# An attention stage and a LoRA FFN stage made one stage, with the LoRA prologue placed in the last attention steps

### What is the reference?

```python
def _gla(x, Wq, Wk, Wv, Wo, Wg, bg, Wog):
    q = (x @ Wq).reshape(B, S, H, DK)
    k = (x @ Wk).reshape(B, S, H, DK) * DK ** (-0.5)
    v = (x @ Wv).reshape(B, S, H, DV)
    alpha = jax.nn.sigmoid((x @ Wg + bg) / GATE_NORM)
    def step(state, inp):
        qt, kt, vt, at = inp
        state = at[..., None, None] * state + kt[..., None] * vt[:, :, None, :]
        out_t = jnp.einsum('bhk,bhkv->bhv', qt, state)
        return (state, out_t)
    ...
    og = jax.nn.sigmoid(x @ Wog)
    return out * og @ Wo

def _mole(x, W, b, A, Bm, Rw):
    gates = jax.nn.softmax(jnp.einsum('bsd,de->bse', x, Rw), axis=-1)
    base = jnp.einsum('bsd,dh->bsh', x, W) + b
    z = jnp.einsum('bsd,edr->ebsr', x, A)
    zg = z * jnp.transpose(gates, (2, 0, 1))[..., None]
    lora = jnp.einsum('ebsr,erh->bsh', zg, Bm)
    return base + SCALING * lora
...
h = _layernorm(x, axis=-1) * (1 + ca) + sa
x = x + ga * _L1_attn_ref(h, ...)
h = _layernorm(x, axis=-1) * (1 + cb) + sb
x = x + gb * _L1_ffn_ref(h, ...)      # _mole, relu, _mole
return x
```

### What does the change do?

The two stages become one function with one set of engine programs and no barrier between them; the LoRA part is unrolled. The LoRA tiles are views of attention buffers that are no longer in use (the stacks lie in `wide` and `og` of slot 0, the hidden layer in `qT`, the second norm output in `htok`). The norms of sequences 0 and 1 for the FFN run in attention steps 6 and 7; the flip of sequence 0, its router product and its router run in step 7, and layer 1 of sequence 0 before the last state product. The clearing of the stacks moves to GpSimd, in step 7 behind the gate of sequence 6, and the first router waits for it. The apply of the norm and the rounding of h move from VectorE to ScalarE. In each LoRA turn the flip and the modulations of the next sequence stand between the parts of layer 1. Each bank has a home, and each use waits for the one that held it before.

```diff
-        lora_ffn(nc, r, psum, out)
+        attention_lora(nc, r, psum, out)
 
...
         rstd_ready, neg_ready, shift_ready, normed = sem("att_rstd_ready"), sem("att_neg_ready"), sem("att_shift_ready"), sem("att_normed")
+        def flat(ap):
+            return ap.rearrange("p a n -> p (a n)")
+
+        def tokens(ap):
+            return ap.rearrange("p (t n) -> p t n", t=T)
+
+        out = [tokens(r["norm_out"][0][:, :]), htok[0][:, :, :]]
...
-                    uses += [("flip", b + 1, 0)] * (n and b + 1 >= SLOTS) + [("og", b, 0), ("og", b, 1)]
+                    uses += [("flip", b + 1, 0)] * (b + 1 >= SLOTS) + [("og", b, 0), ("og", b, 1)]
...
-                    uses += [("cross", b - 1, 0), ("cross", b - 1, 1)] * p + [("alpha", b + 1, 0)] * n
+                    uses += [("cross", b - 1, 0), ("cross", b - 1, 1)] * p + [("alpha", b + 1, 0)] * n + [("down", 0, 0)] * (b == LAST)
...
                     uses.append(("inside", b, 0))
+                    if b == LAST:
+                        uses.append(("ranks", 0, 0))
                 if k == 6 and p:
                     uses.append(("y", b - 1, 0))
-                if k == 7:
+                if k == 7 and n:
                     uses += [("state", b, 0), ("state", b, 1), ("inside", b, 1)]
...
+            uses = [(("flip", B + 1, 0), 0)] + hidden(0) + [(("state", LAST, 0), 6), (("state", LAST, 1), 7), (("inside", LAST, 1), 0), (("down", 1, 0), 1)]
+            uses += ends(0) + [(("cross", LAST, 0), 6), (("cross", LAST, 1), 7), (("ranks", 1, 0), 0)]
+            for b in range(1, B):
+                uses += turn(b)
+            return uses + [(("ranks", LAST, 1), hid_home[B % 2])]
...
-                assert USES[self.made] == use, (USES[self.made], use)
+                assert USES[self.made][0] == use, (USES[self.made], use)
+                held = [was for was, home in USES[:self.made] if home == HOME[use]]
                 self.made += 1
-                if AT[use] >= RING:
-                    what, b, k = USES[AT[use] - RING]
+                if held:
+                    what, b, k = held[-1]
                     signal, count = {
                         "flip": (h_high, b - 1), "alpha": (start_ready, b + 1), "v": (v_ready, 2 * b + k + 1),
                         "q": (q_ready, b * NH + k + 1), "decay": (decay_ready, b * NH + k + 1),
@@ -1262,12 +1328,23 @@
                         "htok": (htok_ready, b + 1), "total": (total_ready, b + 1), "wide": (wide_ready, 2 * b + k + 1),
                         "inside": (inner_ready, 2 * b + k + 1), "state": (state_ready, 3 * b + (2 if k == 0 else 3)),
                         "cross": (outer_ready, 2 * b + k + 1), "y": (added, b + 1),
+                        "down": (zg_ready[0], b + 1), "ranks": (zT_ready[k % 2], b + 1), "hid": (hid_ready, b * KH + k + 1),
+                        "e": (scaled, 2 * b + k + 1),
...
+                def route(b, k):
+
+                    s = b % 2
+                    if b == 0 and k == 0:
+                        dve.wait_ge(gated, LAST)
+                        dve.wait_ge(stack_set, 4)
+                    dve.wait_ge(ring_mm, full("e", b, 1) if k else full("down", b, 0))
...
+                    dve.tensor_copy(parts[:, :, 0:3:2, 0:ER].bitcast(F32R), over(zg[k][s], 2, [P, T, 2, ER])).then_inc(z_high[k], 1)
+                    dve.wait_ge(z_high[k], b + 1)
+                    dve.tensor_tensor(parts[:, :, 1, 0:ER], zg[k][s], parts[:, :, 0, 0:ER], ALU.subtract).then_inc(z_low[k], 1)
...
@@ -1361,13 +1480,29 @@
                             across(b - 1)
                         if k == 4 and b + 1 < B:
                             cumulate(b + 1)
-                        if k == 5 and b + 2 < B:
+                        if k == 5 and b < LAST:
                             moments(b + 2)
+                        if k == 6 and b == LAST - 1:
+                            moments(B + 1)
+                        if k == 4 and b == LAST:
+                            route(0, 0)
                         if k == 7 and b:
                             add(b - 1)
-                states(B - 1)
-                across(B - 1)
-                add(B - 1)
+                states(LAST)
+                moments(B + 2)
+                route(1, 0)
+                across(LAST)
+                for b in range(1, B):
+                    route(b - 1, 1)
+                    if b == 1:
+                        add(LAST)
+                    if b + 2 < B:
+                        moments(B + b + 2)
+                    if b + 1 < B:
+                        route(b + 1, 0)
+                    scale(b - 1)
+                route(LAST, 1)
+                scale(LAST)
...
+                def clear_stack():
+                    pool.wait_ge(outer_ready, 2 * LAST)
+                    pool.wait_ge(gated, LAST)
+                    for k in range(2):
+                        for s in slots:
+                            pool.memset(stack[k][s], 0.0).then_inc(stack_cleared, 1)
+                    pool.wait_ge(stack_cleared, 4)
+                    for k in range(2):
+                        for s in slots:
+                            ones = stack[k][s].rearrange("p t (q n) -> p t q n", q=3)[:, :, 0:3:2, ER:ER + 1]
+                            pool.memset(ones, 1.0).then_inc(stack_set, 1)
+
...
                         decay_v(b, k)
-                        if k == 0 and SLOTS <= b + 1 < B:
+                        if k == 0 and SLOTS <= b + 1:
                             low_h(b + 1)
                         if k == 1:
                             gain(b)
@@ -1447,27 +1601,70 @@
                             gate(b - 1)
                         if k == 6 and b + 1 < B:
                             low_cum(b + 1)
-                        if k == 7 and b + 2 < B:
+                        if k == 5 and b == LAST:
+                            clear_stack()
+                        if k == 7 and b < LAST:
                             rescale(b + 2)
-                join(B - 1)
-                gate(B - 1)
+                        if k == 7 and b == LAST - 1:
+                            rescale(B + 1)
+                low_h(B + 1)
+                rescale(B + 2)
+                join(LAST)
+                gate(LAST)
+                for b in range(1, B):
+                    if b + 1 < B:
+                        low_h(B + b + 1)
+                    if b + 2 < B:
+                        rescale(B + b + 2)
+                    finish(b - 1)
+                finish(LAST)
+
+            @block.sync
+            def _(sp):
+                for b in range(B):
+                    sp.wait_ge(res_ready, b + 1)
+                    sp.dma_start(out_ap[b].rearrange("(t p) n -> p t n", p=P), res[b % 2]).then_inc(stored[b % 2], 16)
+                for s in slots:
+                    sp.wait_ge(stored[s], 16 * (B // 2))
 
...
+                        act.wait_ge(ring_mm, full("flip", b - 2, 0))
+                    elif b > SLOTS:
                         act.wait_ge(ring_mm, full("flip", b - 1, 0))
+                    dst = out[s if b >= B else 0]
                     for t in range(T):
-                        ins = act.activation(out[:, t, :], r["x"][:, b, t, :], ACT.Identity, scale=rstd[s][:, t:t + 1], bias=shift[s][:, t:t + 1])
+                        ins = act.activation(dst[:, t, :], x_tile(b, t), ACT.Identity, scale=rstd[s][:, t:t + 1], bias=shift[s][:, t:t + 1])
                     ins.then_inc(normed, 1)
 
+                def bring_full(b):
+                    act.wait_ge(ring_mm, full("flip", b, 0))
+                    modulate(act, r, hT[b % 2][:, :], bank("flip", b, 0)[:, :], 1, 2 * (b >= B), b % B).then_inc(h_ready, 1)
+
+                def bring_high(b):
...
@@ -1542,7 +1739,7 @@
                     n, p = b + 1 < B, b > 0
                     if p:
                         keep_inner(b - 1, 1)
-                    if n and b + 1 >= SLOTS:
+                    if b + 1 >= SLOTS:
                         bring_h(b + 1)
                     out_gates(b)
                     rest(b)
@@ -1551,14 +1748,43 @@
                         values(b + 1)
                         for k in range(4):
                             query(b + 1, k)
+                    if b == LAST:
+                        normalise(B + 1)
+                        exps(0, 0)
                     keep_inner(b, 0)
+                    if b == LAST:
+                        ranks(0, 0)
                     if n:
                         keep_cum(b + 1)
                         for k in range(4, NH):
                             query(b + 1, k)
+                    if b < LAST:
+                        normalise(b + 2)
+                bring_h(B + 1)
+                for m in range(KH):
+                    relu(0, m)
+                keep_inner(LAST, 1)
+                exps(1, 0)
+                normalise(B + 2)
+                ranks(1, 0)
+                for b in range(1, B):
+                    more = b + 1 < B
```

(180 more changed lines are left out.)

312 lines of the change are left out of this document (38 added, 274 removed).

### Where does the old version spend its time?

One profiled execution on the slowest core, in us unless ns is written; L12 is line 12 of the kernel. 1 busy time (PEld: TensorE's weight loads), 2 busy tenths in 40 slices (PEclk: granted clock), 3 DMA queues, 4 the chain that ended last, 5 costly groups with the idle time before them and its releaser, 6 DMA issues. The chain is left out here.

```text
span 601.3 us, 10256 instructions
## 1 busy us (share of the span) xinstructions
PE 535.4 (89%) x3740; PEld 440.3 (73%) x3740; DVE 407.5 (68%) x1059; ACT 329.7 (55%) x587; POOL 190.0 (32%) x237
## 2 busy tenths in 40 slices
PE   5489999899989999899999999999998629999993
PEld 3468767776767788697888888888887517888873
DVE  5896968796686857476968677776959253567632
ACT  4878777766667886566555445555541013443440
POOL 3412220240020021133646372735535221233211
PEclk9789999999999999899999999999999768999997
DMA  8400000000040000000000000000000000000101
GB/s 315 113 1 2 1 0 1 1 2 0 1 145 26 1 1 1 1 2 1 1 1 3 1 1 1 3 1 1 2 0 3 1 0 0 20 17 19 35 19 35
DMA packets 10657, 11.68 MB, mean 19 GB/s; under 512 B 720, under 2 KB 9360, under 8 KB 10352
## 3 DMA queue, kind: packets, MB, share of 16 engines
q1 hardware_dynamic: 9552, 10.50, 5.2%
q10 hardware_dynamic: 1056, 0.52, 0.3%
HBM read 8.92 MB, written 2.10 MB: 18 GB/s over the span
## 5 line engine op out<-in xcount | busy, mean ns | idle before, releaser
L1063 PE MATMUL bank<-ffn_g_hi,w_hi 128*128 128x512 f32 x288 | 116.8, 406 | 0.1
L1064 PE MATMUL bank<-ffn_g_lo,w_hi 128*128 128x512 f32 x288 | 114.0, 396 | 0.0
L1310 DVE TENSOR_TENSOR_SCAN att_decay<-bank,norm_out 128x512 f32<-128x512 f32 x64 | 77.6, 1214 | 34.0 <-PE bank L1616 34.0
L612 DVE TENSOR_TENSOR ffn_g_lo<-ffn_full,ffn_g_hi 128x512 fp32r<-128x512 f32 x96 | 67.2, 700 | 28.7 <-ACT ffn_full L851 27.4
L1624 PEld LDWEIGHTS bank<-att_qT,h_full 128*128 128x128 f32 x512 | 66.0, 191 | 5.6 <-issue 2.0
L1624 PE MATMUL bank<-att_qT,h_full 128*128 128x128 f32 x512 | 68.0, 276 | 0.6 <-DVE att_state L1334 0.6
L1063 PEld LDWEIGHTS bank<-ffn_g_hi,w_hi 128*128 128x128 f32 x288 | 54.3, 189 | 13.9 <-DVE ffn_g_lo L612 2.2
L1064 PEld LDWEIGHTS bank<-ffn_g_lo,w_hi 128*128 128x128 f32 x288 | 54.3, 188 | 11.7
L1504 ACT COPY att_qT<-bank 128x512 f32<-128x512 f32 x64 | 37.4, 588 | 44.5 <-PE bank L170 41.1
L851 ACT ACTIVATE ffn_full<-bank,cols 128x512 f32<-128x512 f32 x64 | 44.6, 697 | 26.8 <-PE bank L1064 22.0
L1318 DVE TENSOR_TENSOR att_prob<-bank,att_decay 128x512 f32<-128x512 f32 x64 | 42.8, 668 | 22.1 <-issue 20.7
(11 more groups left out here) (226 smaller groups left out, 1241.1 us busy)
## 6 DMA issues: line engine op xcount, KB each, us to landing
w_raw<-in_w_all SPq DMA_DIRECT2D x2, 1152.0 KB, 9.4
out<-lora_res SPq DMA_DIRECT2D x8, 256.0 KB, 2.3
x<-in_x SPq DMA_DIRECT2D x3, 512.0 KB, 11.8
stage<-in_sel SPq DMA_DIRECT2D x1, 640.0 KB, 7.5
v_raw<-in_v_all SPq DMA_DIRECT2D x1, 576.0 KB, 5.9
x<-in_x ACTq DMA_DIRECT2D x2, 256.0 KB, 3.3
w_raw<-in_w_all SPq DMA_DIRECT2D x1, 512.0 KB, 4.8
gain_attn<-in_WqT SPq DMA_DIRECT2D x1, 512.0 KB, 3.2
```

The costliest lines, as they stand in the source:

```text
L612: dve.tensor_tensor(lo, full[j % 4][:, :], hi.bitcast(F32), ALU.subtract).then_inc(low, 1)
L1063: pe.matmul(acc, w[0], x[0], start=start, stop=False)
L1064: return pe.matmul(acc, w[0], x[1], start=False, stop=stop)
L1310: dve.tensor_tensor_scan(decay[at % ND][:, :], bank("decay", b, k)[:, :], ident4[:, :], 0.0, ALU.mult, ALU.add).then_inc(decay_ready, 1)
```

### What were the times without the change?

| what | before |
|---|---|
| median of 3 runs | 605.44 us |
| the profiled execution's own time | 603.37 us |
| its span in the profile | 601.3 us |
| mean granted TensorE clock | 0.962 |
| TensorE (PE) busy | 535.4 us, 89% |
| VectorE (DVE) busy | 407.5 us, 68% |
| ScalarE (ACT) busy | 329.7 us, 55% |
| GpSimd (POOL) busy | 190.0 us, 32% |

### Did it help?

Change in run time: -3.3%.

| | before | after |
|---|---|---|
| median | 606.07 us (604.17 to 607.41, 4 runs) | 586.17 us (585.22 to 587.22, 4 runs) |
| ratio | | 0.9674 (95%: 0.9642 to 0.9707) |
| profiled execution, its own time | 603.37 us | 587.22 us |
| span in the profile | 601.3 us | 585.4 us |
| mean granted TensorE clock | 0.962 | 0.969 |

The change saved 19.9 us. It is inside the range on record (583 to 598), and 4.0 us faster than the likeliest value.

The account below looks back on a forecast made before the run. TensorE was taken to bound both stages and starve between them; 23.6 us that could go, less 4.7 and 3.7 for the pause, zero for steady steps, left 15.2 us saved: 590.2 us, range 583 to 598 for 8 in 10.

Parts of the forecast that it names:

- The size of what could go: Stretch between attention and steady LoRA: of 37.4 us, all but projection (2.0) and one LoRA sequence (11.8), at most 23.6, can go.
- The pause in the last attention step: First router waits for GpSimd's gate and memsets, delaying the last heads: minus 4.7 us, and 3.7 for half clock.
- The charge for the clock: After some 7 us idle in the last attention step, TensorE comes back at half clock: 3.7 us charged.
- The steady turns: Steady LoRA steps: lost wait for the modulated input set against added ScalarE work among the relus, counted as zero.
- The rival that ended on the slow side: First LoRA sequence's layers at half clock (about 10 us), seven steps 1 us longer each: 607 us; no separate chance given.

### Why the prediction came out right, and where its terms missed

**The main cause.** The forecast was that the two stages' seam starves TensorE and that running the first LoRA sequence there shortens the kernel. That holds: the median fell from 606.07 to 586.17 us (ratio 0.9674, 0.9642 to 0.9707). Counted from the first decay scan, the stretch up to the LoRA turn of sequence 2 (a turn is one pass of the LoRA pipeline, one for each sequence) shrank by 17.1 us and five steady turns by 2.6 us. Before, TensorE waited 5.35 us for the last gates and 8.96 us from the last output projection to the first LoRA flip (a transpose on TensorE); after, it has one wait of 7.09 us. The mechanism was right; the likeliest value, 590.2 us, was 4.0 us too high, because two terms were too large and one was put at nothing.

**Two causes at the seam, of which the larger is not the overlap.** With the single stage and early norms kept, but every LoRA product placed behind the last output projection, the kernel took 592.21 us (588.13 to 592.57), against 605.42 us for the kernel before beside it. So 13.2 us come without any overlap: from the start of the projection to the flip 3.6 us passed instead of 12.5, which is 9.0 us of barrier, norms and memsets gone from TensorE's path, 2.6 us are shorter turns and 3.0 us a shorter LoRA prologue, less 1.6 us for an output projection that ran at half clock there. Of the 9.0 us the barrier itself can have been only a small part, by the trace of before: VectorE added attention's last output for 0.7 us, stood idle for 0.98 us at the barrier, and then 5.4 us went to norms and 1.8 us to memsets. No run takes the barrier out alone. The overlap adds 6.0 us of time (6.7 us up to the turn of sequence 2 in the traces). The prediction did not separate the two; it took the whole stretch as one.

**The size of what could go.** The prediction allowed 23.6 us for the stretch: 37.4 less 2.0 for the projection and at most 11.8 for one LoRA sequence. Measured are 17.1 us as the kernel stands, and 17.1 + 5.5 = 22.6 with the first LoRA buffer cleared early, which still leaves TensorE a wait of 3.41 us. So that term was near. The 1.0 us between 23.6 and 22.6 is as much as the last attention step grew: its sixth head's scan starts 12.7 us after its first scan (464.54 - 451.89) instead of 11.7 (459.85 - 448.18). That growth comes from the flip and the down product of sequence 0 (the product that makes its LoRA ranks), which now stand in that step; with all LoRA products behind the projection it was 11.7 again (462.45 - 450.78).

**The pause in the last attention step.** The prediction saw that the first router stands in VectorE's stream behind GpSimd's gate and memsets, and charged 4.7 us for the later return of TensorE and 3.7 us, without a working, for the half clock behind it. Both are there and both were too large. With the first stack (the cleared buffer that the router writes) placed in another free buffer and cleared one step earlier, the kernel took 580.49 us (577.63 to 582.48), 5.7 us less. The rows split it: 3.7 us of later resumption, and 1.9 us of clock, as the same products from the flip to the end of the projection took 5.40 us when they began at granted clock 0.50 and 3.55 us at 1.00. Counted from the sixth head's scan, TensorE comes back after 4.96 us in the kernel before, 9.00 in the kernel after and 5.32 with the stack cleared early. So what was charged with 4.7 measures 4.0, of which 3.7 went with the early stack: GpSimd's gate and the router took what was expected (gate at its old place, router 2.1 us against 2.2), but the memsets took 1.9 us where 2.5 were estimated. The charge for the clock missed because full clock was back after about 4 us. The Trainium skill, TensorE: Matmul & The Clock Gate, section "Wait — 56ns, not 53.3ns?", gives 426.7 and 215.7 ns from start to start for 512 columns at the two levels (1.2 and 2.4 GHz). The chain of before has these rows in LoRA's first layer, in a stretch at granted clock 0.50 and behind it at the full one, so the trace agrees on the first and is about 7% above on the second:

```profile
498.03 0.43 PE bank L170
...
502.09 0.23 PE bank L169
```

**The steady turns: the step that failed.** The prediction counted zero for them, setting the lost wait for the modulated input against ScalarE's extra work between the relus. They gave 2.6 us: 11.17 us a turn instead of 11.70. With the flip and the modulations put back behind the four parts of layer 1, a turn took 11.63 us and the wait for the modulated input was back with 0.48 us. So the order pays 0.46 us a turn, and ScalarE's work among the relus costs TensorE nothing that shows: in the rows of a turn after, TensorE has no wait. In time this is less sure: 587.82 us (586.36 to 591.85), whose ratio to before, 0.9727 (0.9681 to 0.9774), overlaps that of the change.

**The sum.** On record: 23.6 - 4.7 - 3.7 + 0 = 15.2. With the terms as measured: 23.6 less 5.5 for the part of the pause that an early stack removes, less 1.0 for the longer last attention step, plus 2.6 for the turns, 19.7; timed, 19.9. The two charges for the pause were 2.5 to 2.9 us too high (8.4 against 5.5, or 5.9 counted against the kernel before) and the turns 2.6 us too low, both to the same side; the longer last step, which the prediction did not name, took 1.0 us back. The rival that ended on the slow side (half clock through layers 1 and 2, turns 1 us longer) did not occur: layer 1 ran at 0.23 us a product from its start, and turns got shorter.

### What carries over to other kernels?

Price a seam between two stages in two parts, since they are had separately: what the bottleneck engine waits for only because of the barrier and the next stage's prologue (here 9.0 us, had by early norms and one engine program), and what it could do during waits that remain (here 6 us). When work of the next stage is put into an in-order stream, look at the latest of the things that it waits for: a buffer shared for lack of space made the router wait for a gate and memsets and held up a scan that was ready; another dead buffer gave 5.7 us. In this steady pipeline, the transposed input of the next sequence was asked for after half of the first layer's products instead of after all of them, and ScalarE's modulation was done before TensorE needed it; that was worth 0.46 us of a turn of 11.6. Other places were not tried.

### What did the runs show of the hardware beyond that?

- The same wait can end at either clock. Ahead of the output projection of sequence 6 TensorE was idle for 2.17 us in two kernels: in the kernel before the projection took 2.02 us, in the one with all LoRA products behind the last projection 3.58, at a mean granted clock of 0.66 in its stretch. There, timeline and stretch:

```profile
467.40 3.58 PE L1894 MATMUL bank<-att_wo,att_outer 128*128 128x128 f32 x16 [2.17 <-issue]
```

```profile
467.00:472.00 5.00, 4.59 (x26) 4.60 (x27) 0.70 (x3) 0.00 (x0) 2.73 (x11) 0.66 0.00 0
```

- With the first stack cleared early a wait of 3.41 us left the clock at full level, where waits of 5.35 and 7.09 us in the other kernels did not.
- GpSimd cleared 128x384 floats in 0.42 us, about the 0.4 us that VectorE took for the same memsets in the kernel before.
- Small VectorE instructions took several times as long beside a large GpSimd operation, and ended with it. In the kernel after, in the second-layer router of LoRA's first sequence, an instruction whose fifteen likes took 0.26 us took 1.77 us, and ended 0.11 us after GpSimd's gate; the cast with the early stack took 1.52 us instead of 0.26, and ended 0.12 us after the gate. No run here takes the GpSimd operation away, so the cause is read from the coincidence in time alone:

```profile
497.35 1.84 POOL L1564 TENSOR_TENSOR att_outer<-att_outer,att_og 128x768 f32<-128x768 f32 x1
...
497.53 1.77 DVE L1455 TENSOR_TENSOR att_wide<-att_inner,att_wide 128x96 f32<-128x96 f32 x1
```
